# Relative-position scores in DRAM: head as the innermost index

## The diff under test

The rows of `rel_d` in DRAM, and the tiles `rs` and `rel` in SBUF, have the distance (or key) as the outer and the head as the inner index. A row has 199 x 16 values, without the padding of 16 values. A query's 100 distances of all heads are then one run of 1600 values, 6400 bytes, where there were 16 runs of 100 values, 400 bytes. The start of the run moves by 16 values with each query. ScalarE's copy writes, and VectorE's adds read, the tile with a step of 16 values (64 bytes) between neighbouring elements; before, neighbours were next to each other. What is computed is the same.

```diff
-RP = NH * WR + 16
+RP = WR * NH
...
-        rel0 = norm.xt[:].rearrange("t b d -> t (b d)")[:, 0:NH * T].rearrange("q (h k) -> q h k", h=NH)
+        rel0 = norm.xt[:].rearrange("t b d -> t (b d)")[:, 0:NH * T].rearrange("q (k h) -> q k h", h=NH)
...
 def relative(row, p):
-    return row[T - 1:T - 1 + T * (RP - 1)].rearrange("(q r) -> q r", q=T)[p, 0:NH * WR].rearrange(
-        "q (h w) -> q h w", w=WR)[:, :, 0:T]
+    return row[(T - 1) * NH:(T - 1) * NH + T * (RP - NH)].rearrange("(q r) -> q r", q=T)[p, 0:T * NH]
...
-        rs = sb("p1_rs", [T, 2, NH, WR])
+        rs = sb("p1_rs", [T, 2, WR, NH])
...
-                        sp.dma_start(to[p, 0:NH * WR], rs[p, b % 2].rearrange("q h w -> q (h w)")).then_inc(st_r[b % 2], DMA)
+                        sp.dma_start(to[p], rs[p, b % 2].rearrange("q w h -> q (w h)")).then_inc(st_r[b % 2], DMA)
...
-                    nc.scalar.activation(rs[:, b % 2, n % 2 * NH // 2:(n % 2 + 1) * NH // 2, :].rearrange(
-                        "q (o j) w -> q j o w", j=HP), p_r[0:T, :, 0:2 * WR].rearrange("q j (o w) -> q j o w", o=2),
+                    nc.scalar.activation(rs[:, b % 2, :, n % 2 * NH // 2:(n % 2 + 1) * NH // 2].rearrange(
+                        "q w (o j) -> q j o w", j=HP), p_r[0:T, :, 0:2 * WR].rearrange("q j (o w) -> q j o w", o=2),
                         ACT.Copy).then_inc(ra_ok, 1)
...
-                        sp.dma_start(rel[p], relative(from_row, p)).then_inc(ld_rel, DMA)
+                        sp.dma_start(rel[p].rearrange("q k h -> q (k h)"), relative(from_row, p)).then_inc(ld_rel, DMA)
...
                             nc.vector.tensor_tensor(sc[:, n * HG:(n + 1) * HG, :],
                                                     p_s[n][0:T, 0:HG * T].rearrange("q (o k) -> q o k", o=HG),
-                                                    rel[:].rearrange("q (o j) k -> q j o k", j=HP)[:, n],
+                                                    rel[:].rearrange("q k (o j) -> q j o k", j=HP)[:, n],
                                                     ALU.add).then_inc(add_ok, 1)
```

More of the change, by code:

```diff
@@ L365, in begin_load @@
                         for p in parts(T):
-                            sp.dma_start(begin["rel"][p], relative(rel_d[0], p)).then_inc(ld["rel"], DMA)
+                            sp.dma_start(begin["rel"][p].rearrange("q k h -> q (k h)"), relative(rel_d[0], p)).then_inc(ld["rel"], DMA)
                     if n == 2:
```

## The computation

```python
q, k, v = proj(Wq, bq), proj(Wk, bk), proj(Wv, bv)      # b, head, token, 32
dist = arange(T)[:, None] - arange(T)[None, :]
rel_pos = rel_emb[clip(dist, -512, 512) + 512]          # query, key, 32
scores = einsum('bhqd,bhkd->bhqk', q, k)
scores = scores + einsum('bhqd,qkd->bhqk', q, rel_pos)
attn = softmax(scores / sqrt(32), axis=-1)
```

## The kernel as it stood

| what | value |
|---|---|
| median time of 3 runs | 1647.61 us (1647.14 to 1648.93) |
| time of the profiled execution, and its span | 1648.48 us, 1646.7 us |
| TensorE, VectorE, ScalarE, GpSimd busy | 94%, 51%, 48%, 14% of the span |
| first phase, 100 to 320 us | TensorE busy 220.00 of 220 us; DMA engines 66% busy, 211 GB/s |
| passage between the phases, 370 to 395 us | TensorE busy 10.07 of 25 us, granted clock 0.50 |
| second phase, 500 to 700 us | TensorE busy 189.17 of 200 us, VectorE 104.20, ScalarE 139.92; DMA engines 91% busy, 264 GB/s |
| DMA packets | 163213, of which 61682 are under 512 bytes |
| load of relative scores, one batch | 600 KB and 25 KB (queries 0 to 95, and 96 to 99) |
| store of relative scores, one batch | 1194 KB and 49.8 KB |

### One profiled run, no edit

One profiled execution on the slowest core, in us unless ns is written; L12 is line 12 of the kernel. 1 busy time (PEld: TensorE's weight loads), 2 busy tenths in 40 slices (PEclk: granted clock), 3 DMA queues, 4 the chain that ended last, 5 costly groups with the idle time before them and its releaser, 6 DMA issues. The chain is left out here.

```text
span 1646.7 us, 29690 instructions
## 1 busy us (share of the span) xinstructions
PE 1547.5 (94%) x10216; PEld 1238.2 (75%) x10216; DVE 845.7 (51%) x1610; ACT 785.8 (48%) x2039; POOL 225.9 (14%) x296
## 2 busy tenths in 40 slices
PE   5999999985999999999999987999999999999997
PEld 5888888873555555555555547999999999999997
DVE  6666666655555555555555435453544444435332
ACT  4555555555777767776777624432222222222211
POOL 1000000002322322232223212300000000000000
PEclk9999999996999999999999997999999999999999
DMA  5776666678999899989998753321111111111011
GB/s 147 244 234 214 213 218 215 194 247 224 265 276 266 246 266 276 267 247 262 276 270 247 237 145 102 103 68 36 29 33 32 31 30 31 32 31 41 1 41 31
DMA packets 163213, 262.02 MB, mean 159 GB/s; under 512 B 61682, under 2 KB 90482, under 8 KB 159934
## 3 DMA queue, kind: packets, MB, share of 16 engines
q1 hardware_dynamic: 163134, 260.97, 53.9%
HBM read 180.86 MB, written 80.08 MB: 158 GB/s over the span
## 5 line engine op out<-in xcount | busy, mean ns | idle before, releaser
L1455 ACT ACTIVATE arena<-p_ph,p_b_col 128x400 f32<-128x400 f32 x128 | 76.0, 594 | 391.7 <-PE p_ph L56 391.6
L1555 DVE TENSOR_TENSOR arena<-arena,p_pg 128x400 f32<-128x400 f32 x128 | 73.0, 570 | 317.4 <-ACT arena L1455 314.9
L1015 ACT ACTIVATE p_sc<-p_sc,p_nmax 100x100 f32<-100x100 f32 x512 | 185.4, 363 | 29.1 <-DVE p_nmax L1064 29.1
L54 PE MATMUL p_pout<-p_hg_hi,p_w_lo 128*128 128x400 f32 x512 | 183.7, 359 | 2.0 <-DVE p_hg_lo L1561 1.9
L56 PE MATMUL p_pout<-p_hg_hi,p_w_hi 128*128 128x400 f32 x512 | 177.0, 346 | 0.0
L55 PE MATMUL p_pout<-p_hg_lo,p_w_hi 128*128 128x400 f32 x512 | 176.9, 346 | 0.0
L1234 PE MATMUL p_px<-p_cn_raw,p_gt 128*100 128x512 f32 (+1 forms) x384 | 171.9, 597 | 0.5 <-ACT p_gt L1035 0.5
L1207 PE MATMUL p_pup<-p_ct_raw,p_xnt 128*100 128x360 f32 (+1 forms) x512 | 164.0, 473 | 0.0
L1207 PEld LDWEIGHTS p_pup<-p_ct_raw,p_xnt 128*100 128x100 f32 x512 | 82.9, 167 | 67.5 <-issue 6.3
L971 POOL TENSOR_TENSOR p_sc<-p_sc,p_rsum 100x400 f32<-100x400 f32 x128 | 107.2, 869 | 151.9 <-DVE p_rsum L1099 151.9
L1234 PEld LDWEIGHTS p_px<-p_cn_raw,p_gt 128*100 128x100 f32 (+1 forms) x384 | 62.0, 168 | 85.9 <-issue 85.9
(11 more groups left out here) (227 smaller groups left out, 3432.9 us busy)
## 6 DMA issues: line engine op xcount, KB each, us to landing
p_ct_raw<-in_ctx_t SPq DMA_DIRECT2D x32, 1444.0 KB, 6.3
p_cn_raw<-in_ctx_n SPq DMA_DIRECT2D x32, 1280.0 KB
rel_scratch<-p_rs SPq DMA_DIRECT2D x32, 1194.0 KB
p_xt<-rel_scratch SPq DMA_DIRECT2D x32, 600.0 KB
p_w_raw<-in_w SPq DMA_DIRECT2D x32, 256.0 KB, 2.7
q_scratch<-p_q SPq DMA_DIRECT2D x8, 800.0 KB, 5.1
k_scratch<-p_k SPq DMA_DIRECT2D x8, 800.0 KB, 7.9
mem_scratch<-p_w_raw SPq DMA_DIRECT2D x8, 800.0 KB, 3.6
```

The source lines that it names most:

```text
L54: nc.tensor.matmul(out, w[1], x[0], start=first, stop=False)
L1015: last = nc.scalar.activation(sc[:, h, :], sc[:, h, :], ACT.Exp, bias=nmax[:, h:h + 1], scale=SCALE, accum_out=sums[:, h:h + 1])
L1455: nc.scalar.activation(h[:, f % 2, :], p_h[f % 2][:, 0:GT], ACT.Gelu, bias=b1_col[:, f:f + 1]).then_inc(gelu_ok, 1)
L1555: nc.vector.tensor_tensor(h[:, f % 2, :], h[:, f % 2, :], p_g[:, 0:GT], ALU.mult).then_inc(mul_ok, 1)
```

## Forecast, written ahead of the run

TensorE was taken to bound both phases. With full step penalty about +6 us net of the DMA gain, with none -1 to -2 us, a partial penalty possible: about 1650 us, range 1642 to 1661.

## Timing with the edit

Change in run time: +0.94%.

The changed kernel takes 1664.9 us (median of 4 runs, 1663.13 to 1666.43) against 1648.03 us (4 runs, 1647.14 to 1648.93) before: ratio 1.0094, 95% interval 1.0082 to 1.0106. The two medians lie 16.9 us apart, which alone is a ratio of 1.0102, inside that interval; so the kernel is 0.9 to 1.0% slower. The profiled execution took 1665.3 us with a span of 1663.5 us, against 1648.48 and 1646.7 us.

The account below looks back on a forecast made before the run.

Parts of the forecast that it names:

- A stepped write halves ScalarE's rate at most: ScalarE's copy with 64-byte steps: element rate assumed halved at most, so 1.50 us would become 3.0 us.
- The wait that this makes in the first phase: TensorE's next round waits some 0.7 us for the longer copy, once in each of 8 groups: 5 to 6 us.
- The last copy, which the first scores wait for, adds 1.5 us: At the end of ScalarE's copies: the first scores wait for the last one, whose lengthening adds 1.5 us.
- The adds fit into VectorE's wait for TensorE: Second phase: adds go from 0.57 to about 1.0 us, four add 1.7 us per step, inside a 2.42 us wait.
- The emptier DMA queues give back 1 to 2 us: At the passage, TensorE's single 12.0 us wait for k: a faster queue gives back 1 to 2 us, not 12.
- The strongest case for a faster kernel: Steps cost nothing and k, context and first relative scores come earlier, shortening the passage by 5 us: 1642 us.
- the full price of the steps: Full penalty for 64-byte steps in copy and adds: about +6 us net of the DMA gain.
- a free step: No penalty for the 64-byte steps of copy and adds: -1 to -2 us; a penalty was held somewhat likelier than not.
- Slower: Whole kernel slower by over 0.2%: chance 0.40, against 0.37 for within 0.2% and 0.23 for faster.

## Review

### Why the prediction was wrong

The main cause of the slowdown is ScalarE's copy of the relative products, which wrote one value every 64 bytes. A copy went from 1.505 to 2.918 us, and TensorE, which issues a round of products only after the copy of the round before, waited for it. With that access alone put back to neighbouring elements the kernel stood at 1.0007 of the kernel before (0.9997 to 1.0017), where the change had 1.0094 (1.0082 to 1.0106).

- **A stepped write halves ScalarE's rate at most: borne out.** The copy was taken to last 3.0 us at most, and 2.92 us was measured. That was an assumption without a row behind it, so its closeness is luck.
- **The wait that this makes in the first phase: right in kind, too small by half.** This is the step that failed: "0.7 us once in each of 8 groups is 5 to 6 us". The size of one wait was right (0.72 and 0.64 us in the trace), but a group has two places where copies follow each other by about 3.2 us, not one, and the last group has four waits (0.74, 0.75, 0.17 and 0.18 us). TensorE waited 11.3 us for the copy, a group's period grew from 42.71 to 44.19 us, and the phase lost 12.6 us up to its last copy, 0.5 us of it already before the first copy. One pair had been read, 3.25 us apart, and one wait was counted for each group.
- **The last copy, which the first scores wait for, adds 1.5 us: right in kind, somewhat too small.** From the start of the last copy to the first add 7.47 us passed instead of 5.32 us, 2.15 us more; 1.32 us of it is the last copy itself (2.82 against 1.50 us).
- **The adds fit into VectorE's wait for TensorE, so the second phase stays as it is or loses a few microseconds: right.** They took 0.82 us, not the 1.0 us allowed for. Two steady steps of the second phase take 36.64 us in both kernels. In the first three steps, after the passage between the phases, the changed kernel lost 2.4 us; with the adds alone put back that loss shrank by 1.2 us in the trace. The whole kernel's time (1.0084, interval 1.0067 to 1.0101) can't tell this from nothing.
- **The emptier DMA queues give back 1 to 2 us: wrong, they give nothing measurable.** With both engine accesses put back, so that only the DRAM side was changed, the ratio was 1.0003 (0.9994 to 1.0013), although the DMA share in the steady phase fell from 0.91 to 0.84. TensorE's one long wait for the load of k, which was to shrink, was 12.4 us in that kernel against 12.0 us before. It was shorter in the changed kernel (10.7 us), but only beside the slow copy: TensorE's wait just ahead of the second phase's first products had grown there from 3.9 to 5.7 us. What sets the length of the wait for k no run isolates. The strongest case for a faster kernel, a passage shorter by 5 us, rested on the same hope.
- **The range.** Even with the full price of the steps the sum gave only 6 us, and the weight given to a free step pulled the likeliest time down to 1650 us. The losses read from the trace add up to 12.6 + 2.1 + 2.4 - 0.3 = 16.8 us, the last term being what the rest of the kernel gained. Slower held the largest chance, but the range, up to 1661 us, ended 4 us too early.

The rule of two hits on an SBUF line, in the Trainium skill, page Advanced Engine Details and Errata, section Memory Cachelines, puts a penalty on accesses that go to another 16-byte line each time. The runs agree for ScalarE's writes: 2.92 us with one value for each line, 1.51 us with runs of 8.

What is open: of the 2.4 us lost in the first three steps after the passage, about 1.1 us is not accounted for. It is still there in the trace of the kernel in which only the DRAM side was changed, whose first three steps took 47.42 us instead of 46.32 us; whether it belongs to the new DRAM layout or to the spread between executions is not shown, and the time of that kernel (0.9994 to 1.0013) doesn't decide it.

### What to carry to other kernels

When a layout change trades short DMA runs for long ones, look at what the engines' access patterns become. Here the innermost loop of the instruction, not the layout, set the rate: with the loops exchanged so that neighbours are written one after the other, the same layout cost 1.51 instead of 2.92 us for a copy. When one engine's instruction gets longer, walk through the whole period and compare its end with the next need for it at every place, not only at the closest pair first seen; here two places in a group decided the size. The fall of the DMA share from 0.91 to 0.84 was worth nothing in the steady phase, where the bounding engine waits for no DMA.

### What the runs showed of the hardware

- ScalarE writing 1592 float32 values on each of 100 partitions from PSUM to SBUF: 1.505 us with neighbours, 2.918 us with one value every 64 bytes, which is 0.89 ns more for an element ((2918 - 1505) / 1592). In runs of 8 neighbours with 64 bytes from run to run it took 1.506 us.
- ScalarE reading PSUM with a jump to another bank at every element, in that last form: no price that shows (1.506 against 1.505 us).
- VectorE adding 400 elements, one source in SBUF read every 64 bytes, the other in PSUM: 827 instead of 570 ns, 0.64 ns more for an element. The Trainium skill, page Vector Engine (DVE) Microarchitecture Reference, section Measured stream behaviour on trn2, states about 0.65 of a cycle per element for a port that hops between regions at each element, and more for small steps than for large ones; at the 0.96 GHz stated there 0.65 of a cycle is an estimate of 0.68 ns. The 64-byte step here cost about as much as that region hop, and not more. The same step cost VectorE's reads 1.45 times and ScalarE's writes 1.94 times the packed duration.
